# Means of the layer norm: the sum over both channel halves moves from GpSimd into TensorE's accumulation

## The chip, the cores and the metric

The kernel runs on one core of a Trainium2 chip. The metric is the device time of one execution in microseconds, as the median of several runs. Engines are called PE (TensorE), PEld (TensorE's weight loads), DVE (VectorE), ACT (ScalarE), POOL (GpSimd) and SP (SyncE).

## The reference

The input x has 4 images of 256 channels and 64 x 64 pixels. Layer 0 turns it into 49 attention weights per pixel (a dilated 7 x 7 convolution to 128 channels, a 1 x 1 convolution to 49, a softmax) and sums 49 shifted copies of x with them. Layer 1 is elementwise, and then a layer norm over the channels:

```python
y = jax.nn.gelu(yc.T[None, :, None, :] + x * D[None, :, None, None], approximate=False)
out = x + y
o = jnp.moveaxis(out, 1, -1)
mu = jnp.mean(o, axis=-1, keepdims=True)
var = jnp.var(o, axis=-1, keepdims=True)
o = (o - mu) * jax.lax.rsqrt(var + LN_EPS) * ln_w + ln_b
```

The change touches only how `mu` is summed over the 256 channels.

## The kernel before

The work is cut into 8 units: 4 images times the even or the odd rows of one, 32 rows of 64 pixels each. The 256 channels lie as two halves (h) of 128 partitions. A unit has two halves of its rows too (q = 0, 1), 16 rows or 1024 pixels each.

Every engine has an order written out by hand, and semaphores tie them together. In pass n (1 to 7) PE runs the convolution of unit n, cut into 49 steps, and between its steps all that unit m = n - 1 still needs: turning logits and attention, spreading the attention into bands, applying it (`apply`), and the four visits of the layer norm to the PSUM tile `ms`. The last unit, m = 7, has code of its own behind the passes (`last_mean` and others) and its means are not changed.

The layer norm of unit m, for each q, is a chain over all engines:

- DVE adds the residual (`residual`, `o_made`), once per channel half, into `o[:, q, h]`.
- POOL adds the two channel halves of o into `chs` (`sum_rows`, `os_made`).
- PE multiplies by a matrix of 1/256 (`ones`), which sums the 128 partitions (`mean`, `sums_of_columns`, `mean_done`). The 1024 pixels are two matmuls of 512 columns, which put their result on partitions 0 to 63 and 64 to 127 of `ms`, in column groups of their own.
- ACT copies the halves of `ms` until all 128 partitions have all 1024 means (`spread_mean`), and DVE subtracts them from o (`centre`).
- ACT squares (`square`), POOL adds the squares of both halves into `chs` (`sum_squares`, `ss_made`), PE sums the partitions into `ms` (`variance`, `var_done`).
- ACT takes the logarithm and the exponentials of minus half of it (`inverse_deviation`), DVE multiplies (`normalise`, `normed`), ACT scales and shifts, SP stores.

`ms` is one tile for all four visits, so the mean of q = 1 waits for the normalisation of q = 0 (`normed`). Between the visits stand on PE transposes of x (`turn_x`, into `wk`), which ACT (`turned_x`) and DVE (`turned_x_low`) copy out, and convolution steps. POOL's other work is the row differences of the next unit (`make_c0`, `make_c1`, `make_c2`, `make_w`) and a maximum.

Behind the passes `last_mean` for i = 2 and 3 already passes two parts, one per channel half, to matmuls that accumulate:

```python
parts = [quarter(o, i, h) for h in range(HALVES)]
for k, part in enumerate(parts):
    ins = pe.matmul(ms[:, i % 2, :], ones[:, :], part, start=(k == 0), stop=(k == len(parts) - 1))
```

Of the kernel before, what the change touches and what calls it, by code (L numbers as in the profile page):

```python
# [8 lines left out]
ALU = mybir.AluOpType  # L9
# [6 lines left out]
HALVES = CH // P  # L16
# [13 lines left out]
BANK = 512  # L30
LO = 64
# [84 lines left out]
def conv_seq_kernel(nc, x, w1, b1, w2, b2, A, Bvec, Cmat, D, ln_w, ln_b, out):  # L116
    with ExitStack() as ctx:
        def sb(name, shape, dt=F32):
            return ctx.enter_context(nc.sbuf_tensor(name, shape, dt))

        def sem(name):
            return ctx.enter_context(nc.semaphore(name))
# [7 lines left out]
        ones = sb("ones", [P, P])  # L130
# [54 lines left out]
        o = sb("o", [P, 2, HALVES, 16, WIDTH])  # L185
        chs = sb("chs", [P, 2 * BANK])
# [5 lines left out]
        ms = ctx.enter_context(nc.psum_tensor("ms", [P, 2, BANK], F32))  # L192
# [34 lines left out]
        sel_done, bhi, blo = sem("band_spread"), sem("band_high"), sem("band_low")  # L227
        y_done, xs_made, t_made = sem("y_done"), sem("xs_made"), sem("t_made")
        gelu_done, o_made = sem("gelu_done"), sem("o_made")
        os_made, mean_done, d_made = sem("os_made"), sem("mean_done"), sem("centred")  # L230
        mean_spread = sem("mean_spread")
        sq_made, ss_made, var_done = sem("squared"), sem("ss_made"), sem("var_done")

# [35 lines left out]
        def rows_of(par, j):  # L269

            return raw[par][:, :, j:j + 4 * WIN + 1:4, :].rearrange("p h t w -> p t h w")
# [50 lines left out]
        @block.gpsimd  # L322
        def _(pool):
            def amax(n, par):
                pool.wait_ge(amax_part, 2 * n + 2)
                nc.gpsimd.partition_all_reduce(aall[:, par, :], amx[:, par, :], P, ABSMAX).then_inc(amax_all, 1)

            def difference(buffer, par, j):

                nc.gpsimd.tensor_tensor(R[buffer][:, :, :, :], rows_of(par, j + 2), rows_of(par, j),  # L330
                                        ALU.subtract).then_inc(pool_rows, 1)

            def make_c1(n, par):
                if n:
                    pool.wait_ge(row_made, ROW_STEPS * n)
                    pool.wait_ge(raw_in[par], 16 * n + (16 if par else 0))
                difference(5, par, 2)

            def make_c0(n, par):
                pool.wait_ge(row_made, ROW_STEPS * n + 10)  # L340
                difference(0, par, 1)

            def make_c2(n, par):
                pool.wait_ge(vlo, ARRAYS * n + 3)
                difference(4, par, 3)

            def make_w(n, par):
                pool.wait_ge(vlo, ARRAYS * n + 6)
                difference(1, par, 0)

            def sum_rows(m, q):
                pool.wait_ge(o_made, 4 * m + 2 * q + 2)
                if q:
                    pool.wait_ge(var_done, 2 * m + 1)
                nc.gpsimd.tensor_tensor(chs[:, :], o[:, q, 0].rearrange("p r w -> p (r w)"),  # L355
                                        o[:, q, 1].rearrange("p r w -> p (r w)"), ALU.add).then_inc(os_made, 1)

            def sum_squares(m, q):
                pool.wait_ge(sq_made, 4 * m + 2 * q + 2)
                pool.wait_ge(mean_done, 2 * m + q + 1)  # L360
                nc.gpsimd.tensor_tensor(chs[:, :], tg[:, 0].rearrange("p r w -> p (r w)"),  # L361
                                        tg[:, 1].rearrange("p r w -> p (r w)"), ALU.add).then_inc(ss_made, 1)

            def unit(n, par, nxt=True):
                m = n - 1
                make_c2(n, par)
                make_w(n, par)
                if nxt:
                    amax(n + 1, 1 - par)
                    make_c1(n + 1, 1 - par)  # L370
                sum_rows(m, 0)
                sum_squares(m, 0)
                sum_rows(m, 1)
                if nxt:
                    make_c0(n + 1, 1 - par)
                sum_squares(m, 1)

            def border(rows):
                for r in (0, PAD + ROWS):
                    nc.gpsimd.memset(rows[:, :, r:r + PAD, :], 0.0).then_inc(s_border, 1)  # L380

            def constants():
                for n, t in enumerate((id32, id16)):
                    nc.gpsimd.memset(t[:, :], 0.0).then_inc(s_ident, 1)
                    pool.wait_ge(s_ident, 2 * n + 1)
                    nc.gpsimd.affine_select(out=t[:, :], in_=t[:, :], compare_op=ALU.not_equal, fill=1.0, base=0,
                                            pattern=[[-1, P]], channel_multiplier=1).then_inc(s_ident, 1)
                nc.gpsimd.memset(ones[:, :], 1.0 / CH).then_inc(s_const, 1)
                nc.gpsimd.memset(eps[:, :], LN_EPS).then_inc(s_const, 1)
                border(raw0)  # L390

            def selections():
                nc.gpsimd.memset(sel[:, :, :], 0.0).then_inc(s_sel, 1)
                for n, base in enumerate((0, -LO)):
                    pool.wait_ge(s_sel, 7 * n + 1)
                    for s, (v0, v1) in enumerate(SEL_TAPS):
                        v = sel[:, s, SEL_AT:SEL_AT + K7 * COLS].rearrange("p (u c) -> p u c", u=K7)[:, :, v0:v1]
                        nc.gpsimd.affine_select(out=v, in_=v, compare_op=ALU.not_equal, fill=1.0, base=base - v0,
                                                pattern=[[-K7, K7], [-1, v1 - v0]],
                                                channel_multiplier=1).then_inc(s_sel, 1)  # L400

            constants()
            selections()
            for h in range(HALVES):
                pool.wait_ge(first_in[h], 16)
            pool.wait_ge(s_border, 2)
            make_c1(0, 0)
            make_c0(0, 0)
            make_c2(0, 0)
            pool.wait_ge(s_comp, HALVES * K7)  # L410
            border(raw1)
            nc.gpsimd.memset(HL[:].rearrange("p i k -> p (i k)").bitcast(U32), 0).then_inc(late_cleared, 1)
            nc.gpsimd.memset(AT[:].rearrange("p w r c -> p (w r c)").bitcast(U32), 0).then_inc(late_cleared, 1)
            make_w(0, 0)
            pool.wait_ge(s_border, 4)
            make_c1(1, 1)
            amax(1, 1)
            make_c0(1, 1)
            for n in range(1, UNITS - 1):
                unit(n, n % 2)  # L420
            unit(7, 1, nxt=False)
            for i in range(2):
                pool.wait_ge(l_res, 4)
                pool.wait_ge(var_done, 2 * (UNITS - 1))
                nc.gpsimd.tensor_tensor(chs[:, i * BANK:(i + 1) * BANK], quarter(o, i, 0), quarter(o, i, 1),
                                        ALU.add).then_inc(q_sum, 1)

        @block.tensor
        def _(pe):
# [91 lines left out]
                        begin = False  # L521
                ins.then_inc(y_done, 1)

            def sums_of_columns():

                for e in range(2):
                    ins = pe.matmul(ms[LO * e:LO * e + LO, 0, :], ones[:, 0:LO], chs[:, e * BANK:(e + 1) * BANK],  # L527
                                    tile_position=(0, LO * e), skip_group_check=True, start=True, stop=True)
                return ins

            def mean(m, q):
                pe.wait_ge(os_made, 2 * m + q + 1)
                if q:
                    pe.wait_ge(normed, 4 * m + 6)
                sums_of_columns().then_inc(mean_done, 1)

            def variance(m, q):
                pe.wait_ge(ss_made, 2 * m + q + 1)
                pe.wait_ge(d_made, 4 * m + 2 * q + 2)
                sums_of_columns().then_inc(var_done, 1)  # L540

            def turn_x(n, par, g, cold=False):
                if g < 2 and not cold:
# [11 lines left out]
            def unit(n, par):  # L555
# [33 lines left out]
                apply(m, 6)  # L589
                apply(m, 7)  # L590
                mean(m, 0)
                turn_x(n, par, 0)
                turn_x(n, par, 1)
# [57 lines left out]
            for h in range(HALVES):  # L651
                last = pe.matmul(pst[:, 0, h * WIDTH:(h + 1) * WIDTH], cm[:, h * P:(h + 1) * P], states[:, :],
                                 start=True, stop=True)
# [28 lines left out]
            m = UNITS - 1  # L682
# [448 lines left out]
        def _(dve):  # L1131
# [7 lines left out]
            part = lambda b, t0, wins: R[b][:, t0:t0 + wins].rearrange("p t h w -> p (t h w)")  # L1139
# [232 lines left out]

            def centre(m, q, h):
                dve.wait_ge(mean_spread, 3 * (2 * m + q) + 3)
                dve.wait_ge(os_made, 2 * m + q + 1)
                dve.wait_ge(o_made, 4 * m + 2 * q + 2)
                nc.vector.tensor_tensor(flat(o[:, q, h]), flat(o[:, q, h]), both, ALU.subtract).then_inc(d_made, 1)

# [292 lines left out]
            m = UNITS - 1  # L1671
# [144 lines left out]
```

## Time and profile before

| | |
|---|---|
| Median of 3 runs | 821.02 us (820.47 to 821.36) |
| The profiled execution | 820.88 us, its span 819.1 us |
| PE, PEld busy | 771.8 us (94%), 478.9 us (58%) |
| DVE, ACT, POOL busy | 686.0 us (84%), 558.9 us (68%), 189.5 us (23%) |
| Granted TensorE clock, mean of the span | 0.988 |

The span reaches from the first to the last instruction of the program in the trace; the execution's own time holds 1.8 us more. Busy time is the time in which at least one instruction of an engine was at work. Matmuls are pipelined, so the time of a record is longer than what one more matmul costs; the distance of their starts tells that. Times in the trace count from the start of the span.

### The profile page before, as it was taken

How to read it: one execution, taken by the hardware profiler on the slowest of the kernel's cores; microseconds unless marked ns; L12 is line 12 of the kernel's file. 1: busy time of each engine (PE TensorE's matmuls, PEld its weight loads, DVE VectorE, ACT ScalarE, POOL GpSimd, SP SyncE). 2: the span in 40 equal slices, each digit the busy share in tenths (PEclk: the TensorE clock that was granted, in tenths of full speed). 3: DMA queues.
4: the chain of work that ended last, by engine and by line, in shares of the span. 5: the costliest groups of instructions: out<-in, count | busy, mean ns of one | idle time of the engine just before them, and what ended most of it. 6: DMA issues, size and time to landing. Idle time of an engine off the chain costs nothing.

```text
span 819.1 us, 27307 instructions
## 1 busy us (share of the span) xinstructions
PE 771.8 (94%) x12292; PEld 478.9 (58%) x12292; DVE 686.0 (84%) x892; ACT 558.9 (68%) x929; POOL 189.5 (23%) x100
## 2 busy tenths in 40 slices
PE   4999999999999999999999999999999999997895
PEld 4995455675457645664567545764566545763671
DVE  3798998889888988989888988989888888686675
ACT  1356443857876887867786796778785777568746
POOL 3113203114311153024211342114401531022010
PEclk9999999999999999999999999999999999999888
DMA  9406150000432017100702025201701020201104
GB/s 302 118 2 104 23 84 2 4 2 2 103 55 54 2 27 130 39 18 6 146 8 54 2 70 88 55 2 27 130 6 51 2 54 3 54 2 42 41 25 102
DMA packets 133598, 41.78 MB, mean 51 GB/s; under 512 B 133145, under 2 KB 133226, under 8 KB 133226
## 3 DMA queue, kind: packets, MB, share of 16 engines
q1 hardware_dynamic: 132248, 40.01, 21.9%
q8 instruction: 96, 1.57, 0.8%
q10 hardware_dynamic: 1234, 0.04, 0.1%
q14 instruction: 20, 0.16, 0.1%
HBM read 23.27 MB, written 16.78 MB: 49 GB/s over the span
## 4 chain that ended last, share of the span: by engine, by line
PE 52%; ACT 20%; DVE 18%; issue 5%; POOL 3%; DMA 1%; DVEq 0%; SPq 0%; ACTq 0%
PE cv L455 24%; PE wk L496 9%; PE pcomp L624 5%; PE wk L515 4%; ACT chs L802 4%; ACT V L759 4%; PE wk L552 3%; POOL chs L355 2%; PE ms L527 2%; DVE V L1222 2%; DVE o L1370 2%; DVE Z L1263 2%; DVE R L1148 1%; ACT ms L852 1%; DMA w1raw<-in_L_conv_w_dram 1%
## 5 line engine op out<-in xcount | busy, mean ns | idle before, releaser
L455 PE MATMUL cv<-V,W 128*32 128x496 f16 (+6 forms) x7840 | 428.9, 374 | 3.1 <-DVE V L1222 2.2
L455 PEld LDWEIGHTS cv<-V,W 128*32 128x32 f16 (+1 forms) x7840 | 199.5, 96 | 200.8 <-issue 13.7
L759 ACT ACTIVATE V<-R,sc 128x1024 f16<-128x1024 f32 (+1 forms) x88 | 110.2, 1278 | 56.7 <-DVE R L1148 46.4
L330 POOL TENSOR_TENSOR R<-raw 128x1152 f32<-128x1152 f32 x32 | 93.5, 2923 | 206.9 <-DVE V L1222 97.6
L1222 DVE SCALAR_TENSOR_TENSOR V<-R,sc,V 128x1024 f16<-128x1024 f32 (+1 forms) x88 | 113.7, 1311 | 4.7 <-ACT V L759 4.6
L515 PE MATMUL wk<-band,XT 128*128 128x224 f16 (+1 forms) x900 | 98.0, 268 | 2.3 <-DVE band L1349 1.4
L515 PEld LDWEIGHTS wk<-band,XT 128*128 128x128 f16 x900 | 77.0, 99 | 25.9 <-ACT o L825 6.0
L496 PEld LDWEIGHTS wk<-AT,sel 128*128 128x128 f16 x2368 | 73.5, 100 | 15.7 <-issue 11.0
L496 PE MATMUL wk<-AT,sel 128*128 128x16 f16 x2368 | 77.8, 193 | 1.1 <-ACT AT L1070 1.1
L355 POOL TENSOR_TENSOR chs<-o 128x1024 f32<-128x1024 f32 x14 | 45.1, 3224 | 134.5 <-DVE o L1370 125.5
L1148 DVE SCALAR_TENSOR_TENSOR R<-R 128x1024 f32<-128x1024 f32 (+1 forms) x56 | 68.5, 1257 | 0.0
L825 ACT ACTIVATE o<-wk,sc 128x512 f32<-128x512 f32 x56 | 40.1, 731 | 39.8 <-PE wk L515 39.8
L361 POOL TENSOR_TENSOR chs<-tg 128x1024 f32<-128x1024 f32 x14 | 33.9, 2423 | 119.6 <-ACT tg L838 119.6
L816 ACT CAST band<-wk 128x512 f16<-128x512 f32 x74 | 42.8, 591 | 25.4 <-PE wk L496 25.4
L1349 DVE TENSOR_TENSOR band<-wk,band 128x512 f16<-128x512 f32 x74 | 49.3, 687 | 12.5 <-ACT band L816 11.9
L796 ACT ACTIVATE XT<-wk,sc 128x512 f16<-128x512 f32 x64 | 43.0, 679 | 22.3 <-PE wk L552 22.0
L624 PE MATMUL pcomp<-w2t,w1raw 128*128 128x48 f32 x196 | 45.0, 419 | 9.2 <-DMA w1raw<-in_L_conv_w_dram 9.2
L1253 DVE SCALAR_TENSOR_TENSOR XT<-wk,sc,XT 128x512 f16<-128x512 f32 x64 | 46.4, 744 | 6.7 <-ACT XT L796 6.6
L1364 DVE SCALAR_TENSOR_TENSOR tg<-o,dcol,yc 128x1024 f32<-128x1024 f32 x28 | 35.9, 1281 | 17.1 <-ACT o L825 17.1
L624 PEld LDWEIGHTS pcomp<-w2t,w1raw 128*128 128x128 f32 x196 | 43.7, 312 | 9.8 <-issue 9.4
L552 PEld LDWEIGHTS wk<-id,raw 128*128 128x128 f32 x256 | 35.0, 209 | 24.2 <-DVE XT L1253 9.3
L1383 DVE TENSOR_TENSOR o<-o,ms 128x1024 f32<-128x1024 f32 x28 | 33.0, 1216 | 15.6 <-ACT ms L855 15.6
(176 smaller groups left out, 960.0 us busy)
## 6 DMA issues: line engine op xcount, KB each, us to landing
raw<-in_x_dram SPq DMA_DIRECT2D x16, 1024.0 KB, 11.4
out_dram<-o SPq DMA_DIRECT2D x28, 512.0 KB, 4.5
w1raw<-in_L_conv_w_dram SPq DMA_DIRECT2D x2, 3136.0 KB, 16.8
out_dram<-o SPq DMA_DIRECT2D x8, 256.0 KB, 3.4
cm<-in_L_conv_Cmat_dram ACTq DMA_DIRECT2D x1, 32.0 KB, 8.7
dcol<-in_L_conv_D_dram ACTq DMA_DIRECT2D x2, 0.5 KB, 10.0
lnw<-in_L_conv_ln_w_dram ACTq DMA_DIRECT2D x2, 0.5 KB, 7.1
lnb<-in_L_conv_ln_b_dram ACTq DMA_DIRECT2D x2, 0.5 KB, 6.9
```

Source lines behind the costliest of these rows:

```text
L330: nc.gpsimd.tensor_tensor(R[buffer][:, :, :, :], rows_of(par, j + 2), rows_of(par, j), ALU.subtract).then_inc(pool_rows, 1)
L355: nc.gpsimd.tensor_tensor(chs[:, :], o[:, q, 0].rearrange("p r w -> p (r w)"), o[:, q, 1].rearrange("p r w -> p (r w)"), ALU.add).then_inc ...
L455: ins = pe.matmul(to.rearrange("p (w t c) -> p w t c", w=2, c=COLS)[:, :, :, c0:c1], W[:, ws, h * K7 + v, k0:k1], slot(n, a)[:, low, :, t0 ...
L496: ins = pe.matmul(spread_bank(m, r)[:, c * TILES:(c + 1) * TILES].rearrange("p (w j) -> p w j", w=2), sel[:, s, f:f + P], AT[:, :, r:r + 2 ...
L515: ins = pe.matmul(apply_bank(m, y)[:, (r0 - 16 * q) * COLS:(r1 - 16 * q) * COLS], XT[:, xl, 8 * w + j, h, :], band[:, bl, 8 * w + j, r0 - ...
L552: ins = pe.transpose(wk[:, g % 2, c:c + P], rows[:, w:4 * WIDTH:2], id32[:, :])
L624: last = pe.matmul(pcomp[:, g % 3, v * P:v * P + REL], w1h[:, u * K7 + v, :], w2t[:, 0:REL], start=True, stop=True)
L759: nc.scalar.activation(v_array(n, a, 0), array(a), ACT.Identity, scale=sc[:, par, 3:4]).then_inc(vhi, 1)
L1148: nc.vector.scalar_tensor_tensor(out=part(*out), in0=part(*a), scalar=factor, in1=part(*b), op0=ALU.mult, op1=ALU.add).then_inc(row_made, 1)
L1222: nc.vector.scalar_tensor_tensor(out=v_flat(n, a, 1), in0=array_flat(a), scalar=sc[:, par, 3:4], in1=v_flat(n, a, 0), op0=ALU.mult, op1=AL ...
L1253: nc.vector.scalar_tensor_tensor(out=low, in0=wk[:, g % 2, :], scalar=sc[:, par, 3:4], in1=high, op0=ALU.mult, op1=ALU.subtract).then_inc( ...
L1349: nc.vector.tensor_tensor(band[:, 1, :, r, :], spread_bank(m, r).rearrange("p (c t) -> p t c", t=TILES), band[:, 0, :, r, :], ALU.subtract ...
```

## The change

POOL no longer adds the two channel halves of o. PE takes both halves of o itself: four matmuls per mean in place of two, the second two accumulating onto the first. The mean waits for the residuals (`o_made`) and no longer for POOL's sum (`os_made`), which is gone, as is the wait of `centre` for it. The sum of the squares stays on POOL, and waits for `squared`; for q = 1 it waits for `var_done` as well, since `chs` must have been read.

```diff
-            def sum_rows(m, q):
-                pool.wait_ge(o_made, 4 * m + 2 * q + 2)
+            def sum_squares(m, q):
+                pool.wait_ge(sq_made, 4 * m + 2 * q + 2)
                 if q:
                     pool.wait_ge(var_done, 2 * m + 1)
-                nc.gpsimd.tensor_tensor(chs[:, :], o[:, q, 0].rearrange("p r w -> p (r w)"),
-                                        o[:, q, 1].rearrange("p r w -> p (r w)"), ALU.add).then_inc(os_made, 1)
-
-            def sum_squares(m, q):
-                pool.wait_ge(sq_made, 4 * m + 2 * q + 2)
-                pool.wait_ge(mean_done, 2 * m + q + 1)
                 nc.gpsimd.tensor_tensor(chs[:, :], tg[:, 0].rearrange("p r w -> p (r w)"),
                                         tg[:, 1].rearrange("p r w -> p (r w)"), ALU.add).then_inc(ss_made, 1)
...
-                sum_rows(m, 0)
                 sum_squares(m, 0)
-                sum_rows(m, 1)
                 if nxt:
                     make_c0(n + 1, 1 - par)
                 sum_squares(m, 1)
...
-            def sums_of_columns():
-
-                for e in range(2):
-                    ins = pe.matmul(ms[LO * e:LO * e + LO, 0, :], ones[:, 0:LO], chs[:, e * BANK:(e + 1) * BANK],
-                                    tile_position=(0, LO * e), skip_group_check=True, start=True, stop=True)
+            def sums_of_columns(parts):
+
+                for k, part in enumerate(parts):
+                    for e in range(2):
+                        ins = pe.matmul(ms[LO * e:LO * e + LO, 0, :], ones[:, 0:LO], part[:, e * BANK:(e + 1) * BANK],
+                                        tile_position=(0, LO * e), skip_group_check=True, start=(k == 0),
+                                        stop=(k == len(parts) - 1))
                 return ins
 
             def mean(m, q):
-                pe.wait_ge(os_made, 2 * m + q + 1)
+                pe.wait_ge(o_made, 4 * m + 2 * q + 2)
                 if q:
                     pe.wait_ge(normed, 4 * m + 6)
-                sums_of_columns().then_inc(mean_done, 1)
+                sums_of_columns([o[:, q, h].rearrange("p r w -> p (r w)") for h in range(HALVES)]).then_inc(mean_done, 1)
 
             def variance(m, q):
                 pe.wait_ge(ss_made, 2 * m + q + 1)
                 pe.wait_ge(d_made, 4 * m + 2 * q + 2)
-                sums_of_columns().then_inc(var_done, 1)
+                sums_of_columns([chs[:, :]]).then_inc(var_done, 1)
...
             def centre(m, q, h):
                 dve.wait_ge(mean_spread, 3 * (2 * m + q) + 3)
-                dve.wait_ge(os_made, 2 * m + q + 1)
                 dve.wait_ge(o_made, 4 * m + 2 * q + 2)
```

On PE, at the mean of q = 0 in the first pass, before: the last matmuls of `apply` (L515), the mean (L527), two groups of `turn_x` (L552).

```order
L515 MATMUL wk<-band,XT 128x224 x3
L527 MATMUL ms<-chs,ones 64x512 [waits os_made]
L527 MATMUL ms<-chs,ones 64x512
L552 MATMUL wk<-id,raw 128x128 [waits xs_made]
L552 MATMUL wk<-id,raw 128x128 x3
```

And of the changed kernel, where the same functions have the lines L507, L520 and L546.

```order
L507 MATMUL wk<-band,XT 128x224 x3
L520 MATMUL ms<-o,ones 64x512 [waits o_made]
L520 MATMUL ms<-o,ones 64x512 x3
L546 MATMUL wk<-id,raw 128x128 [waits xs_made]
L546 MATMUL wk<-id,raw 128x128 x3
```

The mean stands in the same place of PE's queue; it reads o instead of chs, and three matmuls follow its first instead of one.

On POOL, the rest of a pass behind `make_c1`, before: L355 is the sum of o, L361 that of the squares, L330 a row difference (the one between them is `make_c0`).

```order
L330 TENSOR_TENSOR R<-raw 128x1152 [waits raw_in_even,rows_made]
L355 TENSOR_TENSOR chs<-o 128x1024 [waits o_made]
L361 TENSOR_TENSOR chs<-tg 128x1024 [waits mean_done,squared]
L355 TENSOR_TENSOR chs<-o 128x1024 [waits var_done,o_made]
L330 TENSOR_TENSOR R<-raw 128x1152 [waits rows_made]
L361 TENSOR_TENSOR chs<-tg 128x1024 [waits mean_done,squared]
```

And of the changed kernel, where L355 is now the sum of the squares.

```order
L330 TENSOR_TENSOR R<-raw 128x1152 [waits raw_in_even,rows_made]
L355 TENSOR_TENSOR chs<-tg 128x1024 [waits squared]
L330 TENSOR_TENSOR R<-raw 128x1152 [waits rows_made]
L355 TENSOR_TENSOR chs<-tg 128x1024 [waits var_done,squared]
L330 TENSOR_TENSOR R<-raw 128x1152 [waits v_low] x2
```

Both sums of o are gone, and `make_c0` stands directly behind the first sum of the squares.

## Rows read from the trace of the kernel before

**Rows 1.** The page's first lines: busy time, share of the span, instructions.

```profile
span 819.1 us, 27307 instructions
PE 771.8 (94%) x12292; PEld 478.9 (58%) x12292; DVE 686.0 (84%) x892; ACT 558.9 (68%) x929; POOL 189.5 (23%) x100
```

**Rows 2.** Busy time in stretches of one unit: length, each engine, clock, DMA.

```profile
218.20:308.00 89.80, 87.87 (x1506) 52.38 (x1502) 79.11 (x95) 68.27 (x111) 23.38 (x9) 1.00 0.24 49
...
577.40:667.15 89.75, 87.84 (x1506) 52.41 (x1502) 78.71 (x94) 68.19 (x111) 23.35 (x9) 1.00 0.24 49
```

**Rows 3.** PE groups by shape: busy us, mean ns; idle before, its enders.

```profile
L527 PE MATMUL ms<-chs,ones 128*64 128x512 f32 x112 | 30.2, 616 | 12.2 <-DVE o L1383 7.4 <-POOL chs L361 4.5
```

**Rows 4.** Timelines and one line's durations (ns): start, us, what, [idle before].

```profile
289.44 0.65 PE L527 MATMUL ms<-chs,ones 128*64 128x512 f32 x2 [0.41 <-POOL chs L361]
...
289.92 0.60 PE L527 MATMUL ms<-chs,ones 128*64 128x512 f32 x2
...
802.15 3.60 PE L729 MATMUL ms<-o,ones 128*128 128x512 f32 x8
...
L729 PE MATMUL ms<-o,ones x8: 592/592/592, 802.1 to 805.2; 128*128 128x512 f32 x8
```

**Rows 5.** Timeline around the mean of q = 0, m = 1.

```profile
274.67 1.28 DVE L1364 SCALAR_TENSOR_TENSOR tg<-o,dcol,yc 128x1024 f32<-128x1024 f32 x1
274.83 3.34 POOL L355 TENSOR_TENSOR chs<-o 128x1024 f32<-128x1024 f32 x1 [14.25 <-DVE o L1370]
...
278.23 1.08 PE L527 MATMUL ms<-chs,ones 128*64 128x512 f32 x4
...
279.24 1.22 PE L552 MATMUL wk<-id,raw 128*128 128x128 f32 x8
279.36 1.73 ACT L866 COPY ms<-ms 64x512 f32<-64x512 f32 x3 [0.41 <-PE ms L527]
```

**Rows 6.** Timeline from the centring to the variance of q = 0.

```profile
281.01 1.06 ACT L831 ACTIVATE tg<-tg 128x1024 f32<-128x1024 f32 x1
...
281.89 1.22 DVE L1377 TENSOR_TENSOR o<-o,ms 128x1024 f32<-128x1024 f32 x1
...
283.02 1.22 DVE L1370 TENSOR_TENSOR o<-o,tg 128x1024 f32<-128x1024 f32 x1
...
286.93 2.46 POOL L361 TENSOR_TENSOR chs<-tg 128x1024 f32<-128x1024 f32 x1 [8.76 <-ACT tg L838]
...
288.60 0.69 ACT L796 ACTIVATE XT<-wk,sc 128x512 f16<-128x512 f32 x1 [1.74 <-PE wk L552]
289.30 1.28 ACT L847 ACT_TABLE_LOAD   x1
...
289.44 1.08 PE L527 MATMUL ms<-chs,ones 128*64 128x512 f32 x4 [0.41 <-POOL chs L361]
...
290.60 0.66 ACT L847 ACTIVATE ms<-ms,eps 128x512 f32<-128x512 f32 x1
```

**Rows 7.** Timeline: normalisation of q = 0 and mean of q = 1.

```profile
294.97 2.35 DVE L1383 TENSOR_TENSOR o<-o,ms 128x1024 f32<-128x1024 f32 x2 [1.98 <-ACT ms L855]
...
297.47 1.08 PE L527 MATMUL ms<-chs,ones 128*64 128x512 f32 x4 [1.03 <-DVE o L1383]
```

**Rows 8.** The page's groups: the sum of o on POOL.

```profile
L355 POOL TENSOR_TENSOR chs<-o 128x1024 f32<-128x1024 f32 x14 | 45.1, 3224 | 134.5 <-DVE o L1370 125.5 <-PE ms L527 9.0
```

**Rows 9.** Timeline of the last pass: PE's visits to ms behind the first.

```profile
737.78 1.08 PE L527 MATMUL ms<-chs,ones 128*64 128x512 f32 x4 [0.16 <-POOL chs L361]
...
746.05 1.08 PE L527 MATMUL ms<-chs,ones 128*64 128x512 f32 x4 [1.28 <-DVE o L1383]
...
755.27 1.08 PE L527 MATMUL ms<-chs,ones 128*64 128x512 f32 x4 [1.87 <-POOL chs L361]
```

**Rows 10.** Timeline of DVE during and right behind POOL's sum of o.

```profile
276.84 0.75 DVE L1263 SCALAR_TENSOR_TENSOR Z<-cv,sc,ev 128x512 f32<-128x512 f32 x1
...
278.36 1.22 DVE L1370 TENSOR_TENSOR o<-o,tg 128x1024 f32<-128x1024 f32 x1
```

More of the change, by code:

```diff
@@ L229, in conv_seq_kernel @@
         gelu_done, o_made = sem("gelu_done"), sem("o_made")
-        os_made, mean_done, d_made = sem("os_made"), sem("mean_done"), sem("centred")
+        mean_done, d_made = sem("mean_done"), sem("centred")
         mean_spread = sem("mean_spread")
```

## The prediction

> **What bounds the kernel now.** I read four views in this order. The page's first lines [rows 1] give a span of 819.1 us with PE busy for 94% of it and DVE for 84%, so PE is the first suspect; the run they were taken from lasted 820.88 us (1.8 us of it lie around the span), 0.14 us under the median of 821.02, and I make the sum against 820.88. The busy time in stretches [rows 2] then cuts the span into units. One unit of the steady part lasts 89.80 us, and PE is busy in 87.87 of them at a granted clock of 1.00, which is the 2.4 GHz level; the four full stretches from 218.20 to 577.40 repeat that to 0.03 us of PE work, and the fifth, 89.75 us long, does too. PE therefore has about 1.9 us in a unit in which it does nothing. Anything added to its queue lengthens the unit, unless it falls into those 1.9 us. Third, the PE groups by shape [rows 3] say where the idle time stands: 12.2 us of the whole run stand ahead of the matmuls on ms, those which this change touches, 7.4 of them ended by DVE's normalisation and 4.5 by GpSimd's add of the squares. Last, the timeline of one unit [rows 5 to 7] shows which of these waits could take up new work.
>
> There are four visits to ms per unit: the mean of the upper half of the rows (q = 0), its variance, the mean of q = 1, its variance. Ahead of them PE waits 0.06 us (278.17 to 278.23, worked out from GpSimd's end at 274.83 + 3.34) [rows 5], 0.41 us [rows 6], 1.03 us [rows 7] and nothing. So the GpSimd add that the change removes is almost never what PE waits for. At q = 0 it ends just as PE arrives; at q = 1 PE waits for the normalisation of q = 0 to leave ms, and not for the sum.
>
> **What the change removes.** Fourteen GpSimd adds of 3.22 us, 45.1 us in all [rows 8]. GpSimd is busy for 23% of the span [rows 1] and PE waits for this add only by the 0.06 us above. The removal is therefore worth 0.06 us in each of seven units, 0.4 us. The second add of a unit also stood ahead of the next row difference (make_c0) on GpSimd. No engine's wait for that difference stands in a row I rest on, and I count its earlier end at nothing; the work that hides it is DVE's own queue. The wait of centre for the add goes as well; centre waits for mean_spread, which comes later in any case, so that is worth nothing. The new wait on o_made is met at 274.8, when the residuals of q = 0 are done and GpSimd's add could start [rows 5], 3.4 us before PE arrives. At q = 1 the last residual was done at 284.24 [rows 6], 13 us before.
>
> **What it adds.** Two more fp32 matmuls of 512 columns per mean, 28 in all. Their price is not their duration, since they are pipelined. Each matmul leaves two records. In a visit the two column groups of 64 run side by side: two records start together at 289.44 and two at 289.92 [rows 4], and the next instruction of PE starts 1.01 us after the first (278.23 to 279.24) [rows 5]. The price of one further pair of records is best read at the end of the kernel, where the last means already accumulate both halves in ms: eight records span 3.60 us [rows 4] and one lasts 0.59, so they start (3.60 - 0.59)/7 = 0.43 us apart. The second channel half adds two pairs of records, so 2 x 0.43 = 0.86 us per mean, 14 x 0.86 = 12.0 us. The bounds: no less than this, since 512 columns cannot pass faster than in that row; no more than 1.01 if each half costs a visit of its own, and 4 x 0.43 = 1.72 if the column groups cease to pair once two halves are queued. I take 0.86, because in rows 4 pairs form within a visit and the later ones keep the 0.43 us distance.
>
> The visit's 1.01 us is 0.15 more than two distances of 0.43. The Trainium skill (TensorEngine Tiling (Array Packing), Key Properties) states that a change of the tiling mode drains TensorE; that would be an overhead paid on entering and leaving a visit, where 128-column or 32-column tiles give way to 64-column ones, and the two halves share one mode. By that rule the second half is without it, 0.86 us; were it paid again the sum would take 1.01.
>
> **What of it reaches the end.** I follow one unit.
> - The mean of q = 0 starts 0.06 us earlier and lasts 0.86 longer: everything behind it on PE, the transposes and the convolution, moves by +0.80.
> - ScalarE's three copies of the mean (279.36 to 281.09) [rows 5] end at 281.89 instead. DVE began centring at 281.89 without idle time before it [rows 6], behind its own queue. The gelu behind the copies ended at 282.07 and ends at 282.87, still ahead of the residual that reads it (283.02). So the chain centre, residual, square, GpSimd's add of the squares keeps its times to within 0.06 us, and that add still ends at 289.39.
> - PE was free for the variance of q = 0 at 289.03 and waited 0.41. It now arrives at 289.83: the wait is gone and the variance starts 0.39 later, not 0.80. Here half of the price seems absorbed.
> - But ScalarE's logarithm doesn't follow the variance. Ahead of it on ScalarE stand a copy of turned x, which waited 1.74 us for PE's transposes and so moves by +0.80, and a table load of 1.28 us right behind it; the logarithm started at 290.60, the moment the table was in [rows 6]. It moves to 291.40, later than the variance's end (289.83 + 1.08 = 290.91). The exponentials and the normalisation (294.97, after DVE's idle time on ScalarE) follow by +0.80, and so does the mean of q = 1, which starts when the normalisation is done [rows 7]. PE's wait there grows from 1.03 to 1.44: what the earlier wait absorbed is given back.
> - The mean of q = 1 lasts 0.86 longer and no wait stands ahead of the variance behind it. The unit grows by 0.80 + 0.86 = 1.66 us.
>
> Seven such units (m = 0 to 6) give 11.6. I count the last like the others: it has the same order of waits, 0.16 at the variance and 1.28 at the mean, and its last variance waits 1.87 for a chain that starts at the mean of q = 1 [rows 9]. 820.88 + 11.6 = 832.5, and against the median **832.6 us**.
>
> **Rivals.**
> - *The price is partly absorbed by PE's own waits.* If the logarithm followed the variance (+0.39) and not ScalarE's queue, six units would grow by 0.39 + 0.86 = 1.25 and the last, with 0.16 to absorb, by 0.64 + 0.86: 9.0 us, 830.0. If the 0.41 and the 1.03 swallowed the first mean's price whole, 7 x 0.86 = 6.0 us, 827.0. For it: the waits are there. Against: the 1.74 us wait on PE ahead of the table load. It decides if that copy's wait were shorter than 0.80.
> - *The added matmuls cost more than a steady stream.* At 1.01 each 14.1 - 0.4 = 13.7, 834.7; at 1.72, 24.1 - 0.4 = 23.7, 844.7. For it: the 0.15 us around a visit; against: the even 0.43 us of the eight records.
> - *Not slower.* GpSimd's add of o and DVE operations block each other. In rows 5 the add starts during a DVE operation with two SBUF inputs (274.67 to 275.95) and lasts 3.34 us. DVE does not lose by it: what it starts before the add ends are operations on PSUM of 0.75 us, one behind the other, and the next residual (278.36) starts after the add, without idle time before it and 1.22 us long [rows 10]. If the removal nevertheless pulled the DVE chain forward by more than 1.44 us between the two means, the 12.2 us of waits ahead of ms [rows 3] would all go: 12.0 - 12.2 = -0.2, 820.8 us. The Trainium skill (SBUF — State Buffer, Who interferes with whom) has the pair of ports that GpSimd shares with VectorE as an exclusive lock that the later one waits for; by that, DVE operations begun within an add, with two SBUF inputs, would be the stretched ones and the removal would give their time back; rows 10 show none there, so by this row the rule gives nothing back.
>
> **How the numbers follow.** Forecast 0.74, with 831.6 to 833.6 as its own range for tenths of a microsecond per unit that I follow wrongly; absorption 0.12 (827.0 to 830.0); dearer matmuls 0.09 (834.7 to 844.7); not slower 0.05, of which 0.02 for a real gain. The range reaches to the top of absorption and just over the 1.01 case: 829.5 to 835.0. A measurement of this kernel tells about 0.2% (1.6 us) from no change. Slower by more than that 0.95, within it 0.03, faster 0.02.
>
> **What would show it.** In the profile after: eight records per mean whose next instruction starts 1.87 us behind the first; units of 91.46 us; the wait ahead of the variance of q = 0 gone and the one ahead of the mean of q = 1 at about 1.44; ScalarE's logarithm starting right behind its table load; DVE's durations unchanged, and fourteen GpSimd operations fewer. A next instruction more than 2.1 us behind the first, or a wait ahead of the second mean that shrinks, would make the prediction wrong.

## The result and the profile after

| | before | after |
|---|---|---|
| Median (4 runs each) | 820.75 us (820.24 to 821.36) | 833.71 us (831.75 to 834.18) |
| The profiled execution, its span | 820.88, 819.1 us | 834.09, 832.2 us |
| From the first visit to ms to the last | 188.48 to 755.27 | 188.57 to 766.71 |

The ratio is 1.015 with a 95% interval of 1.0137 to 1.0162: slower, by 1.5%. The forecast was 832.6 in a range of 829.5 to 835.0. The table's last row splits the 13.1 us by which the span grew. From the first visit to ms to the last, that is in the seven passes, it grew by 578.14 - 566.79 = 11.35 us, where 11.6 were forecast. The first pass, from its first visit on, grew by 1.72 us (188.57 to 220.02 in place of 188.48 to 218.21), the five units behind it by 7.89 together or 1.58 each (to 676.84 in place of 667.14), and the last by 1.74. The last unit's own part behind that visit took 832.2 - 766.7 = 65.5 us in place of 63.8, and that 1.7 us nobody had forecast.

The page's first lines after, against [rows 1]:

```profile
span 832.2 us, 27391 instructions
PE 785.3 (94%) x12348; PEld 485.5 (58%) x12348; DVE 685.5 (82%) x892; ACT 558.7 (67%) x929; POOL 144.6 (17%) x86
```

PE's busy time grew by 13.5 us, POOL's fell by 44.9, DVE's and ACT's stayed. PE's share of the span is as before, since the span grew with its work.

Busy time in stretches of one unit, columns as in [rows 2]:

```profile
220.03:311.39 91.36, 89.40 (x1514) 52.99 (x1510) 78.97 (x95) 68.25 (x111) 16.82 (x7) 1.00 0.24 48
...
585.50:676.85 91.35, 89.39 (x1514) 53.07 (x1510) 78.74 (x94) 68.21 (x111) 16.83 (x7) 1.00 0.23 48
```

A unit takes 91.36 us, 1.56 more than the 89.80 of [rows 2] (1.66 forecast). PE is busy 1.53 us more of it and still idle for 1.96 us: the idle time is as large as before, and stands elsewhere. The PE groups on ms, against the 12.2 us of [rows 3]:

```profile
L520 PE MATMUL ms<-o,ones 128*64 128x512 f32 x112 | 27.1, 603 | 10.5 <-DVE o L1376 10.5
L520 PE MATMUL ms<-chs,ones 128*64 128x512 f32 x56 | 15.1, 618 | 1.9 <-POOL chs L355 1.9
```

Together 12.4 us, nearly as before. POOL's part fell from 4.5 to 1.9, which is one wait in the last pass; DVE's rose from 7.4 to 10.5. The timeline of one pass shows how one turned into the other. It holds the mean of q = 0, the chain behind it, and the mean of q = 1, and answers to [rows 5 to 7]:

```profile
279.92 1.94 PE L520 MATMUL ms<-o,ones 128*64 128x512 f32 x8
...
281.79 1.22 PE L546 MATMUL wk<-id,raw 128*128 128x128 f32 x8
281.90 1.73 ACT L860 COPY ms<-ms 64x512 f32<-64x512 f32 x3 [1.13 <-PE ms L520]
...
283.71 1.22 DVE L1370 TENSOR_TENSOR o<-o,ms 128x1024 f32<-128x1024 f32 x1
...
288.76 2.46 POOL L355 TENSOR_TENSOR chs<-tg 128x1024 f32<-128x1024 f32 x1 [26.52 <-ACT tg L832]
...
291.13 0.69 ACT L790 ACTIVATE XT<-wk,sc 128x512 f16<-128x512 f32 x1 [2.45 <-PE wk L546]
...
291.51 1.08 PE L520 MATMUL ms<-chs,ones 128*64 128x512 f32 x4
...
291.84 1.28 ACT L841 ACT_TABLE_LOAD   x1
...
293.13 0.66 ACT L841 ACTIVATE ms<-ms,eps 128x512 f32<-128x512 f32 x1
...
293.81 1.28 ACT L846 ACT_TABLE_LOAD   x1
...
297.51 2.35 DVE L1376 TENSOR_TENSOR o<-o,ms 128x1024 f32<-128x1024 f32 x2 [2.69 <-ACT ms L849]
...
300.01 1.94 PE L520 MATMUL ms<-o,ones 128*64 128x512 f32 x8 [1.50 <-DVE o L1376]
```

- The visit costs 281.79 - 279.92 = 1.87 us in place of 1.01: 0.86 for the second channel half, in both means.
- The squares' sum on POOL ends at 291.22, before PE comes to the variance at 291.51: PE no longer waits there.
- ACT waits 2.45 us for PE's transposes (1.74 before), so its table load ends at 293.12, and the logarithm starts at 293.13, while the variance was done at 291.51 + 1.08 = 292.59. A second table load (293.81) stands between it and the exponentials. The normalisation and the mean of q = 1 follow.
- PE waits 1.50 us ahead of that mean, in place of 1.03.

### The profile page after: what moved, and what is told of

It is laid out like the page before. It is cut to its first block, busy times and chain, and to the rows that moved or that the text cites. A ratio compares the mean times of both kernels' runs of the same rounds, so it can differ in the third digit from the quotient of the medians.

```text
span 832.2 us, 27391 instructions
## 1 busy us (share of the span) xinstructions
PE 785.3 (94%) x12348; PEld 485.5 (58%) x12348; DVE 685.5 (82%) x892; ACT 558.7 (67%) x929; POOL 144.6 (17%) x86
## 4 chain that ended last, share of the span: by engine, by line
PE 59%; ACT 18%; DVE 16%; issue 5%; DMA 1%; POOL 0%; DVEq 0%; SPq 0%; ACTq 0%
PE cv L447 26%; PE wk L488 9%; PE wk L507 8%; PE pcomp L618 5%; ACT chs L796 4%; ACT V L753 4%; PE ms L520 3%; PE wk L546 3%; DVE V L1216 2%; DVE Z L1257 2%; DVE R L1142 1%; ACT ms L846 1%; DMA w1raw<-in_L_conv_w_dram 1%; DVE XT L1247 1%; DVE o L1376 1%
## 5 line engine op out<-in xcount | busy, mean ns | idle before, releaser
L330 POOL TENSOR_TENSOR R<-raw 128x1152 f32<-128x1152 f32 x32 | 93.5, 2922 | 220.5 <-DVE V L1216 97.9
L507 PE MATMUL wk<-band,XT 128*128 128x224 f16 (+1 forms) x900 | 98.9, 269 | 2.4 <-DVE band L1343 1.4
L507 PEld LDWEIGHTS wk<-band,XT 128*128 128x128 f16 x900 | 77.4, 99 | 26.4 <-ACT o L819 6.1
L355 POOL TENSOR_TENSOR chs<-tg 128x1024 f32<-128x1024 f32 x14 | 33.9, 2424 | 297.0 <-ACT tg L832 297.0
L546 PEld LDWEIGHTS wk<-id,raw 128*128 128x128 f32 x256 | 35.0, 209 | 24.2 <-issue 20.1
L546 PE MATMUL wk<-id,raw 128*128 128x128 f32 x256 | 43.6, 307 | 1.2 <-DVE ut L1476 0.9
```

What stands on the lines that cost most here:

```text
L507: ins = pe.matmul(apply_bank(m, y)[:, (r0 - 16 * q) * COLS:(r1 - 16 * q) * COLS], XT[:, xl, 8 * w + j, h, :], band[:, bl, 8 * w + j, r0 - ...
L546: ins = pe.transpose(wk[:, g % 2, c:c + P], rows[:, w:4 * WIDTH:2], id32[:, :])
```

## The experiments

Each kernel's ratio is to the kernel before, run on the same chip. In the profiles, "unit" is the length of one unit from one variance of q = 1 to the next.

| | median us | ratio (95%) | unit us | first to last visit us |
|---|---|---|---|---|
| before | 821.0 | 1 | 89.80 | 566.8 |
| the change | 833.7 | 1.0137 to 1.0162 | 91.36 | 578.1 |
| first mean alone | 826.03 | 1.005 to 1.0078 | 90.52 | 572.2 |
| second mean alone | 826.41 | 1.0056 to 1.0081 | 90.64 | 572.8 |
| POOL's sum gone alone | 821.47 | 0.9992 to 1.0009 | 89.74 | 566.6 |
| the change, POOL's sum kept | 833.09 | 1.013 to 1.0157 | 91.36 | 578.0 |
| the change, table early | 821.93 | 1.0 to 1.0018 | 89.79 | 567.1 |
| before, table early | 812.35 | 0.9883 to 0.991 | 88.69 | 558.9 |
| the change, last wait filled | 832.61 | 1.0128 to 1.0159 | 91.35 | 578.1 |

### Each mean alone

The two halves of the change, one at a time. In the kernel before, for q = 0:

```diff
-                sum_rows(m, 0)
...
-                pe.wait_ge(os_made, 2 * m + q + 1)
+                if q == 1:
+                    pe.wait_ge(os_made, m + 1)
+                else:
+                    pe.wait_ge(o_made, 4 * m + 2 * q + 2)
...
-                sums_of_columns().then_inc(mean_done, 1)
+                sums_of_columns([chs[:, :]] if q == 1 else halves_of(q)).then_inc(mean_done, 1)
...
```

Here `halves_of(q)` is the list of the two channel halves of o, and `sums_of_columns` takes its parts as in the change. The second kernel is the same with the two values of q exchanged (there POOL's sum of the squares of q = 1 waits for `var_done`, as in the change).

> Only the mean of q = 0 takes both halves of o on PE; that of q = 1 is as before, with POOL's sum. Theory (the whole price reaches the end): that mean is 0.86 us longer, the 0.13 us by which PE came to it late falls away, and what the wait ahead of the variance absorbs comes back ahead of the mean of q = 1. 7 x 0.73 = 5.1 us more, 825.9 to 826.2. Rival (the waits absorb it): the normalisation follows the variance, 7 x 0.3 = 2 us or less, 821 to 823. Units of 90.5 us by the first, 90.1 or less by the second.

> Only the mean of q = 1 takes both halves of o on PE; that of q = 0 is as before. Theory: 0.86 us per unit with nothing to absorb it, 7 x 0.86 = 6.0 us, 827.0, and waits ahead of ms as before (0.41 and about 1.0 us). Rival (the price depends on which visit, since the waits stand behind the first): under 5 us. With the run of the first mean alone the two should add up to the 13 us of the whole change, less the 1.7 us that lie in its last unit: 11 us.

The first mean alone gave 826.03 us, the second 826.41 (827.0 expected). Units of 90.52 and 90.64, where absorption wanted 90.1 or less for the first. By the visits from the first to the last they cost 5.4 and 6.0 us, together 11.4, which is the 11.35 of the whole change. PE's waits, first in the kernel with the first mean alone:

```profile
277.75 0.65 PE L527 MATMUL ms<-o,ones 128*64 128x512 f32 x2
...
297.84 0.65 PE L527 MATMUL ms<-chs,ones 128*64 128x512 f32 x2 [1.50 <-DVE o L1390]
```

then with the second alone:

```profile
289.40 0.65 PE L529 MATMUL ms<-chs,ones 128*64 128x512 f32 x2 [0.40 <-POOL chs L363]
...
297.43 0.65 PE L529 MATMUL ms<-o,ones 128*64 128x512 f32 x2 [1.03 <-DVE o L1392]
```

The longer first mean is what turns 1.03 into 1.50; the second finds the waits as they were and adds its whole price behind them. The first costs a little less, 0.72 us a unit instead of 0.84 to 0.86, because it also ends PE's late start behind POOL's sum (the rows for this stand below, with the prediction's term for the removal).

### POOL's sum gone, PE's work as before

The changed kernel, with the mean leaving channels 128 to 255 out:

```diff
-                sums_of_columns([o[:, q, h].rearrange("p r w -> p (r w)") for h in range(HALVES)]).then_inc(mean_done, 1)
+                sums_of_columns([o[:, q, h].rearrange("p r w -> p (r w)") for h in range(1)]).then_inc(mean_done, 1)
```

> The changed kernel with the matmuls of the upper channel half alone: the mean leaves out channels 128 to 255. So POOL's sums of o are gone and PE's work is that of before. Theory: the removal alone is worth 0 to 0.13 us per unit, 0 to 0.9 us, 820 to 821; the visits cost 1.01 us. Rival (the removal frees DVE through the shared port, or a matmul that reads o costs more than one that reads chs): over 2 us faster, or over 1 us slower.

821.47 us, no difference (0.9992 to 1.0009). The rival in which DVE gets time back from POOL falls: DVE's busy time in a unit is 79.08 us against 79.11 in [rows 2]. The timeline:

```profile
278.37 1.08 PE L520 MATMUL ms<-o,ones 128*64 128x512 f32 x4
279.38 0.87 PE L546 MATMUL wk<-id,raw 128*128 128x128 f32 x5
...
289.72 0.65 PE L520 MATMUL ms<-chs,ones 128*64 128x512 f32 x2 [0.53 <-POOL chs L355]
...
297.72 0.65 PE L520 MATMUL ms<-o,ones 128*64 128x512 f32 x2 [1.00 <-DVE o L1376]
```

A visit that reads o costs 1.01 us like one that reads chs (278.37 to 279.38). Measured against the chain that leads to the squares, PE gets to the variance 0.1 us earlier, and it waits 0.53 in place of 0.41 there: even most of the small gain of the removal goes into the next wait, since the chain behind the mean waits for DVE's queue [rows 6].

### The change with POOL's sum kept

POOL makes both sums again, though PE does not read them:

```diff
+            def sum_rows(m, q):
+                pool.wait_ge(o_made, 4 * m + 2 * q + 2)
+                if q:
+                    pool.wait_ge(var_done, 2 * m + 1)
+                nc.gpsimd.tensor_tensor(chs[:, :], o[:, q, 0].rearrange("p r w -> p (r w)"),
+                                        o[:, q, 1].rearrange("p r w -> p (r w)"), ALU.add).then_inc(os_made, 1)
...
+                pool.wait_ge(os_made, 2 * m + q + 1)
...
+                dve.wait_ge(os_made, 2 * m + q + 1)
```

> The changed kernel with POOL's fourteen sums of o kept, though nothing reads them (squares and centring wait for them as before). Theory: PE's visits set the time, so 833 to 834 as without them, units of 91.4 us. Rival (the removal gave part back): over 1.5 us slower than the changed kernel, 835 or more. The tail's stretches at 1.2 GHz may move it by 1 to 2 us either way: the start of the last unit's own part tells the units' share without them.

833.09 us and units of 91.36, as without the sum. PE's wait is the same too, with POOL's unread sum beside it:

```profile
292.21 3.00 POOL L355 TENSOR_TENSOR chs<-o 128x1024 f32<-128x1024 f32 x1 [1.53 <-PE ms L528]
...
299.47 0.65 PE L528 MATMUL ms<-o,ones 128*64 128x512 f32 x2 [1.50 <-DVE o L1385]
```

With the run before, this separates the two halves of the change: taking POOL's 45 us away makes no difference beyond 0.1% in either kernel, and PE's two extra matmuls per mean are the difference.

### The table load, in the changed kernel and in the one before

In the kernels so far ACT has one automatic table load of 1.28 us ahead of the logarithm and another ahead of the exponentials (289.30 and 291.27 in the kernel before). The edit loads one table for both by hand, ahead of the copy of turned x that waits for PE:

```diff
+                table_of_ln()
                 turned_x(n, par, 2)
                 inverse_deviation(m, 0)
```

> The changed kernel with ScalarE's table of logarithm and exponential loaded by hand ahead of its third copy of turned x (q = 0), in the idle time in which it waits for PE; the two automatic loads ahead of the logarithm and of the exponentials go. It tests whether ScalarE's queue is what gave the absorbed 0.41 us back. Theory: the logarithm follows the variance (0.5 us earlier) and the exponentials come 1.28 earlier, 1.76 us together, more than the 1.50 us of PE's wait ahead of the mean of q = 1, which goes: 7 x 1.5 = 10.5 us less than the changed kernel, 823. Rival (the wait hangs on DVE or on POOL): a wait of 1 us or more stays, 830 or more.

> The same table load in the kernel before. Theory: the logarithm stays (it starts when the variance is done in any case), the exponentials come 1.28 us earlier, and the waits of 1.03 us in six units and 1.28 in the last go: 7.4 us less than before, 813.5, the fastest so far. The price of the accumulation in PE, this kernel against the changed one with the same load, is then 7 x (1.72 - 0.13 - 0.41) = 8.3 us or, where the 0.41 us aren't absorbed, 11 us. Rival (something else waits right behind, such as the copies of turned x): 3 us or less faster than before.

This is the test of the step on which half of the argument rests: that the absorbed 0.41 us are given back by ACT's queue. In the changed kernel the wait ahead of the mean of q = 1 is gone, as PE's groups show (idle time behind the second bar), and the time is 821.93 (823 expected):

```profile
L520 PE MATMUL ms<-o,ones 128*64 128x512 f32 x112 | 27.1, 605 | 0.0
L520 PE MATMUL ms<-chs,ones 128*64 128x512 f32 x56 | 15.1, 618 | 1.9 <-POOL chs L355 1.9
```

This run takes both loads away, so the vanished wait alone does not tell what held the logarithm: the second load's 1.28 us would have taken most of the 1.50 us in any case. ACT's own row does. The variance ends at 288.65 + 1.08 = 289.73, and the logarithm now starts with it:

```profile
289.78 0.66 ACT L841 ACTIVATE ms<-ms,eps 128x512 f32<-128x512 f32 x1 [0.81 <-PE ms L520]
```

In the kernel before, the same edit gave 812.35 us, 1% faster than before and the best of this study (813.5 expected). Its ACT and PE around the variance:

```profile
286.24 0.69 ACT L796 ACTIVATE XT<-wk,sc 128x512 f16<-128x512 f32 x1 [0.44 <-PE wk L552]
288.22 0.66 ACT L847 ACTIVATE ms<-ms,eps 128x512 f32<-128x512 f32 x1 [1.29 <-PE ms L527]
288.91 1.77 ACT L852 ACTIVATE ms<-ms 64x512 f32<-64x512 f32 x3
```

```profile
287.09 1.08 PE L527 MATMUL ms<-chs,ones 128*64 128x512 f32 x4 [0.41 <-POOL chs L361]
288.10 5.32 PE L455 MATMUL cv<-V,W 128*32 128x480 f16 x100
293.35 0.74 PE L552 MATMUL wk<-id,raw 128*128 128x128 f32 x4
294.02 1.08 PE L527 MATMUL ms<-chs,ones 128*64 128x512 f32 x4
```

The logarithm now waits for the variance itself, the exponentials follow it at once, without the second table load of 1.28 us, and PE comes to the mean of q = 1 (294.02) without a wait. The accumulation in PE costs 89.79 - 88.69 = 1.10 us a unit between these two kernels, against 1.56 where ACT's queue holds the logarithm. So the 0.41 us ahead of the variance is kept once ACT is out of the way (2 x 0.86 - 0.13 - 0.41 = 1.18 expected). If only the second load had mattered and the first had still held the logarithm, the price would be about 1.4 us by an estimate from the same waits: 1.72, less 0.13 and 0.41, plus the 1.50 - 1.28 = 0.22 that would stay ahead of the mean of q = 1. From the first visit to the last it is 567.1 - 558.9 = 8.2 us; the medians differ by 9.6. The profiles' parts behind the last visit differ by 1.5 (65.3 and 63.9 us), which accounts for the rest; what lengthens that part is the next question.

### The wait ahead of the last variance filled

Ten matmuls whose result nobody reads, put into that wait of the changed kernel:

```diff
             m = UNITS - 1
+            pe.wait_ge(d_made, 4 * (m - 1) + 4)
+            for _ in range(10):
+                pe.matmul(ms[:, 1, 0:5 * 2 * REL], id16[:, :], W[:, 0, 0:5, :].rearrange("p s k -> p (s k)"),
+                          start=True, stop=True)
             variance(m - 1, 1)
```

> The changed kernel with ten fp16 matmuls of 480 columns, whose result nobody reads, in PE's wait of 1.87 us ahead of the last variance, where every profile so far has PE idle for 2.9 us of 5 and some have a stretch at 1.2 GHz right behind. It tests the 1.7 us by which the last unit's own part is longer in the changed kernel's profile. Theory A (PE's idleness there lets the clock fall): no stretch at 1.2 GHz around the transposes of the last logits, that part 0.9 us shorter, 832.8. Theory B (when a stretch at 1.2 GHz falls has to do with where the run stands, not with this wait): no change beyond the scatter of the runs, 833 to 834.

First what was to be explained. In stretches of the last unit's own part, columns as in [rows 2], the changed kernel (the transposes of the last logits; the first matmuls of its apply):

```profile
768.82:772.20 3.38, 3.38 (x16) 3.31 (x17) 1.34 (x4) 1.99 (x4) 0.00 (x0) 0.51 0.34 87
...
794.01:799.68 5.67, 5.67 (x30) 3.91 (x31) 0.75 (x1) 1.19 (x2) 0.00 (x0) 0.52 0.00 0
```

and the same instructions in the kernel before:

```profile
757.38:759.86 2.48, 1.97 (x16) 1.73 (x17) 1.31 (x3) 2.00 (x4) 0.00 (x0) 1.00 0.42 113
781.72:786.55 4.83, 4.83 (x30) 3.56 (x31) 0.75 (x1) 1.20 (x2) 0.00 (x0) 0.62 0.00 0
```

The transposes take 0.90 us more at a granted clock of 0.51 than at 1.00, and the first matmuls of apply 0.84 more at 0.52 than at 0.62: 1.74 together, which is the whole 1.7. PE had been idle ahead of the transposes for 1.03 us, and for 1.87 ahead of the variance before them, in both kernels. With that second wait filled the median was 832.61 us. Its one profile has the transposes at full speed, while the first matmuls of apply still ran at a granted clock of 0.54 (5.52 us from their start to the next group's):

```profile
763.41 2.19 PE L679 MATMUL ms<-W,id 128*128 128x480 f16 x10
765.53 1.08 PE L520 MATMUL ms<-chs,ones 128*64 128x512 f32 x4
767.55 1.09 PE L690 MATMUL wk<-id,Z 128*128 128x128 f32 x8 [0.94 <-DVE Z L1261]
768.48 1.04 PE L690 MATMUL cv<-id,Z 128*128 128x128 f32 x8
```

The transposes are as theory A wants them, but the part behind the last visit became only 0.5 us shorter (65.0 in place of 65.5), not 0.9, and the interval of the ratio overlaps that of the changed kernel. The wait does not decide it alone either. All eight profiles with the wait unfilled have PE idle for 1.86 or 1.87 us there; the kernel before and the one with the second mean alone had the transposes at full speed behind it, and the other six had some or all of them at the lower clock. Nothing here tells chance from cause, and that stays open.

## Why the prediction was right

- *PE bounds the unit, with 1.9 us to spare.* Right. The kernel with POOL's sums gone and PE's work as before does not differ from before, and the one with POOL's work kept and PE's grown does not differ from the change.
- *0.86 us per mean.* Right: 1.87 against 1.01 per visit in every profile. The start distance of 0.43 us of the last means held for a visit with two column groups, and the 0.15 us around a visit was paid once. That agrees with the rule of the Trainium skill (TensorEngine Tiling (Array Packing), Key Properties) by which a change of the tiling mode, and not of the tile alone, drains TensorE. What the 0.15 us consist of no run separates.
- *The removal is worth 0.06 us in each of seven units.* Mis-sized. The 0.06 us is counted from the modelled end of the matmul ahead. With the first mean alone, where nothing holds PE up, the mean starts 0.07 us ahead of that end (277.75 against 276.96 + 0.86), so in the kernel before PE was 0.13 us late. The last pass has nothing to gain: POOL's sum ended there at 726.10, before PE came without a wait at 726.82. The five full units accordingly grew by 1.58 each where 1.66 were forecast, and the last by 1.74; the sum is 11.35 in place of 11.6. The rows, of the first mean alone and then of the kernel before:

```profile
276.96 0.86 PE L514 MATMUL wk<-band,XT 128*128 128x320 f16 x6
```

```profile
277.31 0.86 PE L515 MATMUL wk<-band,XT 128*128 128x320 f16 x6
...
278.23 0.65 PE L527 MATMUL ms<-chs,ones 128*64 128x512 f32 x2
...
722.76 3.34 POOL L355 TENSOR_TENSOR chs<-o 128x1024 f32<-128x1024 f32 x1 [38.85 <-DVE o L1370]
...
726.03 0.86 PE L515 MATMUL wk<-band,XT 128*128 128x320 f16 x6
...
726.82 0.65 PE L527 MATMUL ms<-chs,ones 128*64 128x512 f32 x2
```

- *The chain to the squares keeps its times.* Within 0.1 us. The distance from the mean of q = 0 to the sum of the squares grew from 286.93 - 278.23 = 8.70 to 288.76 - 279.92 = 8.84, so PE's margin ahead of the variance, 0.3 us, is smaller than the 0.44 it would have had.
- *The wait ahead of the variance is absorbed and given back by ACT's queue.* Right. In the changed kernel's profile the logarithm starts at its table load's end, 0.54 us after the variance is done. With the loads out of that place it starts with the variance, and the price of a unit falls from 1.56 to 1.10. The wait ahead of the mean of q = 1 became 1.50 (1.44 forecast).
- *The last unit's own part is as before.* This step, which the sum made without saying so, failed. It took 1.7 us more: rows show the transposes at a granted clock of 0.51, the 1.2 GHz level, where they had run at 2.4 GHz before, and the first matmuls of apply at 0.52 in place of 0.62. Why the clock fell there stays open. The profiled run lasted 834.09 us against the 832.5 forecast for it; without this part's 1.7 it would have been 832.4. The median of 833.71 lies within the stated range, and 0.1 us outside the likeliest case's own range of 831.6 to 833.6.
- *The rivals.* Absorption fell with the first mean alone; dearer matmuls fell by the 1.87; the shared ports fell with DVE's unchanged busy time. The trace agrees with the rule of the Trainium skill on the shared ports (SBUF — State Buffer, Who interferes with whom), by which the later of the two engines waits: in the kernel before, the thirteen sums of o that began within a DVE operation with two SBUF inputs lasted 3.2 to 3.35 us, the one that did not 2.37, and no such DVE operation started within a sum, so that DVE had nothing to get back.

## What to carry to other kernels

Where one engine is busy for 98% of the steady part, work moved to it from an engine with idle time costs its steady price less only what the busy engine had waited for the freed one, here 0.13 us a unit: look for that wait first. A wait further down the busy engine's queue only absorbs new work if the chain that ends the wait does not hang on the same engine again; here it did, by a copy that another engine's queue had in front. The same rows that priced the loss showed the gain: an engine's table load behind such a copy, and a second one in the chain, cost 8.7 us, which one load for both, put into an idle stretch, gave back.

## What the runs showed of the hardware

- Two fp32 matmuls of 512 columns in two column groups of 64 occupy PE for 1.01 us, four of them that accumulate in pairs for 1.87: each further pair costs 0.86, two records 0.43 us apart.
- A table set loaded by hand for logarithm and exponential together let both run without a load between them; the automatic loads had put 1.28 us ahead of each.
- The scatter of the runs (831.75 to 834.18 us for the changed kernel, 820.24 to 821.36 for the one before) is of the size of what a stretch at 1.2 GHz over the last unit's transposes and matmuls costs, 0.8 to 0.9 us each. Whether the scatter comes from there was not measured.
